# Image stage: a pair's taps issued behind its scores, its values turned last, four gather buffers in place of three

## What was changed

On TensorE the taps of pair p - 2 are issued directly behind the scores of pair p, ahead of the transposes. For the first pair of each group of four, whose taps start a new sum in the bank, they are issued behind the transposes. The product of pair p - 2 then follows, and the values of pair p - 1 are turned last. `kvsel` has four slots where it had three, so that the gathers run up to four pairs ahead, and each batch of window numbers that is read into registers covers four pairs.

```diff
-        SLOTS = 3
+        SLOTS = 4
         kvsel = sb("kvsel", [C, SLOTS, 2, 2, TOPK * WPIX])
...
                     for p in range(PAIRS + 2):
                         if p < PAIRS:
                             scores(p)
+
+                        opens = p >= 2 and (p - 2) % GROUP == 0
+                        if p >= 2 and not opens:
+                            convolve(p - 2)
                         if 1 <= p <= PAIRS:
                             transposes(p - 1)
+                        if opens:
+                            convolve(p - 2)
+                        if p >= 2:
+                            attend(p - 2)
+                        if 1 <= p <= PAIRS:
                             values(p - 1)
-                        if p >= 2:
-                            convolve(p - 2)
-                            attend(p - 2)
```

## The program it belongs to

```python
_, idx = jax.lax.top_k(logits, TOPK)                 # 4 of 49 windows
kv_sel = jax.vmap(lambda t, i: t[i])(kv_pix, idx)
...
att = jnp.einsum('bpqhd,bpkhd->bphqk', q_pix * SCALE, k_sel)
att = jax.nn.softmax(att, axis=-1)
o = jnp.einsum('bphqk,bpkhd->bpqhd', att, v_sel).reshape(B, P2, W2, C)
o = _unwin(o)
lepe = _dwconv(v_img, lepe_w, lepe_b).transpose(0, 2, 3, 1)   # 5x5
o = (o + lepe) @ wo_w + wo_b
```

## Where the time went without the edit

| | |
|---|---|
| Median of three runs | 10832.1 us (10815.46 to 10833.55) |
| Profiled execution, its own time | 10800.28 us |
| Its span | 10798.5 us |
| TensorE (PE) busy | 8564.2 us, 79% |
| VectorE (DVE) busy | 8935.9 us, 83% |
| ScalarE (ACT) busy | 6274.0 us, 58% |
| GpSimd (POOL) busy | 6010.2 us, 56% |

### One profiled run, no edit

How to read it: one execution, slowest core, us unless ns; L and a number is a source line. 1 busy time by engine, 2 the same in 40 slices (tenths; PEclk the granted TensorE clock), 3 DMA queues, 4 the chain that set the end, 5 groups by cost and what they waited for, 6 DMA issues and landing times. The chain is left out here.

```text
span 10798.5 us, 196681 instructions
## 1 busy us (share of the span) xinstructions
PE 8564.2 (79%) x61658; PEld 3676.9 (34%) x61658; DVE 8935.9 (83%) x10968; ACT 6274.0 (58%) x11797; POOL 6010.2 (56%) x3646
## 2 busy tenths in 40 slices
PE   6888888888888888677777777777777777778860
PEld 3555555555555555222222222222222222222210
DVE  6677777666677776799999999999999999999984
ACT  5666666666666666555555555555555555555543
POOL 2222222222222222678787877878787887887760
PEclk9999999999999999889898988898888888898875
DMA  2222222232222222111111111111111111111119
GB/s 66 67 67 67 67 67 67 72 73 68 67 67 67 67 67 67 42 33 40 33 40 33 38 34 35 38 32 40 33 39 34 36 37 32 40 32 38 35 44 267
DMA packets 855791, 591.00 MB, mean 55 GB/s; under 512 B 621424, under 2 KB 725872, under 8 KB 848464
## 3 DMA queue, kind: packets, MB, share of 16 engines
q1 hardware_dynamic: 751440, 423.61, 16.9%
q0 software_dynamic: 49152, 100.76, 2.5%
q10 hardware_dynamic: 54016, 51.91, 1.5%
HBM read 109.27 MB, written 103.81 MB: 20 GB/s over the span
## 5 line engine op out<-in xcount | busy, mean ns | idle before, releaser
L1161 POOL TENSOR_TENSOR b_hh<-b_hh,b_cn 128x1024 f32<-128x1024 f32 x1600 | 3834.0, 2413 | 1040.3 <-DVE b_hh L1416 1040.2
L1416 DVE TENSOR_TENSOR_SCAN b_hh<-b_dA,b_ub 128x512 f32<-128x512 f32 x3200 | 3864.9, 1208 | 0.0
L1285 ACT ACTIVATE b_dA<-b_db,b_negA 128x448 f32<-128x448 f32 x3200 | 1980.4, 634 | 1723.8 <-PE b_db L1510 1717.9
L270 POOL DMA_DIRECT2D kvsel<-kv x1536 | 1104.3, 721 | 3054.7 <-issue 2409.3
L1408 DVE TENSOR_TENSOR b_ub<-b_ub,b_bn 128x512 f32<-128x512 f32 x3200 | 2175.0, 680 | 358.2 <-PE b_ub L1510 338.2
L1510 PE MATMUL b_ub<-b_rows,b_pick 96*64 96x512 bf16 x6400 | 1398.4, 438 | 1004.3 <-DVE b_hh L1416 954.0
L1510 PEld LDWEIGHTS b_ub<-b_rows,b_pick 96*64 96x64 bf16 x6400 | 357.9, 110 | 3177.7 <-DVE b_hh L1416 2520.3
L1510 PE MATMUL b_db<-b_rows,b_pick 96*64 96x512 bf16 x6400 | 1253.5, 414 | 221.0 <-ACT b_dA L1285 217.9
L546 DVE SCALAR_TENSOR_TENSOR oacc<-vpad,vec,oacc 128x1064 f32<-128x1064 f32 (+1 forms) x934 | 1199.1, 1301 | 11.4
L1546 PE MATMUL b_acc<-b_hh,b_gather 64*32 64x512 f32 x12800 | 1047.4, 717 | 2.8 <-POOL b_hh L1161 2.8
L387 ACT ACTIVATE prob<-score,nmax 128x256 f32<-128x256 f32 (+1 forms) x1600 | 736.1, 474 | 283.5 <-DVE nmax L517 193.2
(11 more groups left out here) (180 smaller groups left out, 12310.6 us busy)
## 6 DMA issues: line engine op xcount, KB each, us to landing
b_rows<-b_term SPq DMA_DIRECT2D x2400, 64.0 KB, 2.0
kvsel<-kv SPq DMA_DIRECT2D x1600, 64.0 KB, 2.0
kvsel<-kv POOLq DMA_DIRECT2D x1536, 64.0 KB, 2.0
xpad<-in_x SPq DMA_DIRECT2D x18, 1568.0 KB, 10.7
ys<-ysb ACTq DMA_DIRECT2D x16, 1600.0 KB, 8.4
b_yc<-ys SPq DMA_DIRECT2D x100, 256.0 KB, 2.7
xr<-b_xo SPq DMA_DIRECT2D x100, 256.0 KB, 2.7
x<-x3pad SPq DMA_DIRECT2D x16, 1568.0 KB, 18.1
```

Of the source, the lines that this page charges most:

```text
L270: eng.dma_start(kvsel[:, slot, j, :, WPIX * t:WPIX * (t + 1)].unsqueeze(1), kv[:, bass.ds(at[t], 1), :, :]).then_inc((s_kv, s_kg)[j][slot] ...
L1161: nc.gpsimd.tensor_tensor(out=now, in0=now, in1=cn[:, par, :].unsqueeze(1).broadcast_to([C, 2, HT]), op=ALU.mult).then_inc(s_pm, 1)
L1285: nc.scalar.activation(later(dA[:, k % DEEP, :]), later(db[k % 2][:, :]), ACT.Exp, scale=negA[:, 8 * q + e:8 * q + e + 1]).then_inc(s_a, 1)
L1416: nc.vector.tensor_tensor_scan(hh[:, k // 2 % PDEEP, HT * (k % 2):HT * (k % 2 + 1)], dA[:, k % DEEP, :], ub[(UNITS * par + k) % 3][:, :], ...
```

## A guess before measuring

The ring between the engines, none of them full, was taken to bound the pair loop. A third of 13.9 + 4.4 = 18.3 us, counted as 6.5 us an image, gave 10832 - 105 = 10727 us, range 10640 to 10800.

## On the chip

Run time went down by 1.5%.

The change makes the kernel faster: 10654.8 us (median of four runs, 10641.3 to 10676.8) against 10823.8 us for the kernel before, measured beside it. The ratio is 0.9848, with a 95% interval of 0.9825 to 0.987, or about 165 us.

A forecast was written before the change was run, and what follows sets the result against it.

The forecast's parts named there:

- The taps fill the gap ahead of the transposes: In the pair loop, taps of three pairs in four enter TensorE's gap, freeing the next scores by up to 0.96 us.
- The fourth buffer takes most of the 4.4 us an image: In the pair loop, gathers are freed a pair earlier, taking most of TensorE's 4.4 us wait for gathered keys.
- A third of 18.3 us an image, 105 us in all: Of TensorE's 18.3 us idle time an image, a third goes: 6.5 us, or 105 us over 16 images.
- ScalarE's floor: In the pair loop of one image, ScalarE's own work of 101 in 122 us sets the least time.
- Values turned last release buffers later, and could make it slower: Strongest opposite case: later buffer release and too-long taps cost a net 2 us an image, 10865 us; slower: 0.06.

## Afterwards

### Why the prediction was right on the side and the range, and wrong on the size

**What made the kernel faster.** Taps issued behind the scores do work in a gap in which TensorE had waited for ScalarE's scaled probabilities; that takes them out of the path from the transposes to the next scores. With four buffers this alone moved the time from 10774.3 to 10633.8 us, 140 us, and the idle time ahead of the transposes from 274.4 to 153.3 us. The fourth buffer alone gave 10774.3 us against 10818.7 us. But the buffer is also the condition of the first part: with three buffers the early taps made a ratio of 1.0005, since 144 us of idle time ahead of the transposes turned into 130 us of waiting for gathered keys. The third part, the values turned last, gave nothing.

**"The taps fill the gap ahead of the transposes": right.** Before, TensorE idled 0.96 us ahead of the transposes in the pair read, and then the taps stood ahead of the next scores. After, taps stand in that place and the transposes follow at once. The taps had been ready all along, but TensorE could not take them while the transposes ahead of them waited: the Trainium skill, TensorE: Matmul & The Clock Gate, section "The mechanism", states that matmuls start and end strictly in program order. By that rule ready work gains only when it is issued ahead of the work that waits, and the traces agree: in order of issue, the tap blocks of 1.0 to 2.1 us never overtook a waiting transpose.

**"The fourth buffer takes most of the 4.4 us an image": right as a term, wrong as a role.** Alone it gave 44 us, 2.8 us an image, and the waits for keys within the images went. The prediction took it for a side gain that is added to that of the order. The runs show that it decides the sign: the complete new order on three buffers took 10937.7 us against 10818.7 us, and on four it is 165 us faster than the kernel before.

**"A third of 18.3 us an image, 105 us in all": the step that failed.** The prediction took 18.3 us an image of TensorE's idle time, 13.9 us ahead of the transposes and 4.4 us for keys, as the most that can go. It counted a third, because ScalarE's 101 us of work in a loop of 122 us was near. (A third is 6.1 us an image or 98 us; the 6.5 us and 105 us that it used are slightly more.) Measured over the 16 images the two waits fell by 106.2 + 58.3 = 164.5 us, 10.3 us an image, 56% of that bound. The sum took one share for all waits, and they do not go alike. In the three iterations of four whose taps come ahead of the transposes, the waits there went whole, from 97 us to none, and the waits for keys went but for some 5 us in the images. In the iterations that open a group, whose taps come behind the transposes, they stayed nearly as they were, 150 us before and 136 us after. ScalarE's floor was read rightly (100.7 us of work, now in 113 us), but it lay further off than the third allowed: from 122 down to 101 us there was room for 21 us, and 9 were used. The measured time, 10654.8 us, lies in the range of 10640 to 10800 us, at its fast end; the point of 10727 us had 62% of the gain (105 of 169 us by the medians). That the two falls add up to the gain holds for the change, where TensorE's busy time stayed the same (3524.7 and 3524.6 us); with the values last and four buffers, taps as before, they fell by 91 us and the stage by only 47 us.

**"Values turned last release buffers later, and could make it slower": right, and held off by the fourth buffer.** With three buffers and values last alone the kernel took 10915.2 us against 10802.2 us. The scores that read a buffer anew start 5.76 us after its values are turned (median), where the kernel before left 6.45 us. A gather takes 4.8 us or more: in the kernel with the new order and three buffers GpSimd started 0.6 us after the values' end, issued four transfers of 0.72 us, and each landed 2.0 us after its issue began (median before), 0.6 + 3 x 0.72 + 2.0 = 4.8 us. The scores came 4.92 us after the values' end at 3119.75 us, behind a wait for keys:

```profile
3119.09 0.66 PE L807 MATMUL upper<-ident,kvsel 128*128 128x128 f32 x4
...
3120.36 2.87 POOL L270 DMA_DIRECT2D kvsel<-kv  x4 [5.36 <-PE upper L807]
...
3124.67 0.69 PE L782 MATMUL score<-kvsel,qs 32*64 32x256 f32 x16 [1.14 <-DMA kvsel<-kv]
```

Not every gather is so quick. Of 112 in the kernel before whose landings the trace has, half had landed 4.8 us after the release, but a quarter took over 5.1 us and a tenth over 6.0 us. TensorE waited for keys 84 times before and 249 times with the values last. The Trainium skill, DMA: Bandwidth & Descriptors, section "Anatomy of one DMA — SWDGE (gpsimd) path", puts the fixed part of a transfer at about 2.0 us, most of it until the write is confirmed; the 2.0 us of the trace agrees with it.

The late release is only about half of that loss of 113 us. The waits for keys grew by 188 us and those ahead of the transposes fell by 127 us, 61 us net; the other 57 us are TensorE's own busy time (3524.7 to 3582.0 us in the image stage), which the prediction had no term for. Values turned behind the transposes were followed after 0.44 us by the taps (or after 0.53 us by the product); turned last, they were followed after 0.59 us by the scores.

With four buffers the gather has a pair more: in the kernel after, values end at 2949.39 us and the scores that need the buffer start at 2957.72 us, 8.33 us later. So the late release costs nothing any more. But turning the values last brings nothing either: with four buffers and early taps it took 16 us off the waits ahead of the transposes and put 32 us on TensorE's busy time. With values behind the transposes the ratio was 0.9831 (0.9805 to 0.9857), with values last 0.9848 (0.9825 to 0.987).

**What stays open.** The fourth buffer also makes the engines that gather read window numbers in six batches of four pairs an image where there were eight of three. How much of its 44 us comes from that and how much from the depth was not tried. Why TensorE's work that follows the turned values starts later when it is the scores is not shown either; only the times are.

### What to carry to other kernels

When an engine that works in order waits at one instruction while later work stands ready behind it, issue that work ahead of the wait, in a piece about as long as the wait. Before doing so, ask what else the same stretch of work releases: here it also freed the gather buffers, and the time that the early taps gained came back nearly whole as waiting for data until there was one more buffer. Count the engine's busy time beside its waits: with four buffers and the taps as before, moving the values made a wait shorter by 58 us and the work longer by as much. Test the parts of a joint change in combination, not only one by one; a buffer worth 0.4% alone was worth 2.6% under the new order (1.0112 against 0.9848).

### What the runs showed that was not expected

The waits that are left ahead of the transposes lie, but for 1.6 us, in the iterations whose taps open a group of four. There the taps are not early: the kernel has them wait until VectorE has merged the group before. Half of these waits, 48 of 96, are longer than 1.5 us, and they make up 96 of the 138 us that are left (47 such waits and 102 us before). In one of them in the kernel after, VectorE had two blocks of its own taps in hand when a group became ready, then merged it, and only then made the reciprocals, although the exponentials were done at 2957.4 us; ScalarE's scaling and the transposes followed late. The timeline (start us, length us, engine, work):

```profile
2955.99 2.50 DVE L546 SCALAR_TENSOR_TENSOR oacc<-vpad,vec,oacc 128x1008 f32<-128x1008 f32 x2
...
2958.52 0.75 DVE L565 TENSOR_TENSOR oacc<-upper,oacc 128x320 f32<-128x320 f32 x2
2959.20 0.17 DVE L524 RECIPROCAL rinv<-psums 128x4 f32<-128x4 f32 x1
...
2960.40 1.06 PE L795 MATMUL turn<-ident,prob 128*128 128x128 f32 x8 [2.00 <-ACT prob L397]
...
2962.81 1.08 PE L819 MATMUL upper<-pT,vT 128*32 128x64 f32 x32
...
2963.82 1.11 PE L807 MATMUL upper<-ident,kvsel 128*128 128x128 f32 x4
2964.86 0.74 PE L782 MATMUL score<-kvsel,qs 32*64 32x256 f32 x16
```

From the scores at 2957.72 us to those at 2964.86 us it took 7.14 us, where the pairs around took 3.7 to 4.7 us. The wait of 2.00 us is followed by a stretch at a lower granted clock (the column behind POOL's), in which product and values took 1.08 and 1.11 us where they had taken 0.65 and 0.66 us:

```profile
2962.00:2965.00 3.00, 3.00 (x47) 1.85 (x53) 1.27 (x4) 2.34 (x8) 1.85 (x3) 0.50 0.56 157
```

A granted clock of 0.50 is the lower of its two levels, 1.2 GHz. The kernel before shows 0.55 from 3080 to 3082 us, behind a wait of 2.19 us at the same place in the group, so this is no cost of the change; in neither kernel has it been removed.
